# Maxima of a unit joined and turned in two rounds instead of three, in a two-layer attention and expert kernel

## The chip, the cores and the metric

The kernel runs on one core of one Trainium2 chip. The metric is the time on the device in microseconds; the median of three runs is given, and one further run was profiled. Smaller is better.

## What is computed

The input is 2048 tokens of 256 values and a context of 1601 rows of 192 values. Two layers each add a cross-attention and a feed-forward part with routed experts to the tokens. The change touches only the attention, which is in both layers:

```python
q = (x @ q_w + q_b).reshape(B, N, H, hd).transpose(0, 2, 1, 3)      # 16 heads of 16
attn = jnp.einsum('bhnd,bhmd->bhnm', q * scale, k)
attn = jax.nn.softmax(attn, axis=-1)
out = jnp.einsum('bhnm,bhmd->bhnd', attn, v)
out = out.transpose(0, 2, 1, 3).reshape(B, N, C)
return out @ proj_w + proj_b
```

## The kernel before

The attention of a layer is cut into 16 units: 4 blocks of 512 queries times 4 groups of 4 heads (heads 0 to 3 of the group). A unit walks through 13 tiles of 128 keys (`kt` 0 to 12). For every tile and head TensorE makes a score tile (`score`, L698: four matmuls side by side, 32 columns of the array each), ScalarE takes its exponential (`probabilities`, L1072), and TensorE multiplies the four heads' exponentials with the values (`weigh`, L714), one tile later; the last tile of a unit is weighed in `kt` 0 of the unit that follows.

The softmax needs the maximum of each query's scores beforehand. While a unit is worked on, the maxima of the next one are made: 64 items (`max_item`, L670 on TensorE, L1271 on VectorE), 16 for each head, spread over the tiles by the table `ITEMS`. Item 31 is in tile 6, item 47 in tile 9 and item 63 in tile 12, behind that tile's `weigh`. The maxima become three extra rows (96 to 98) of the stacked queries, so that a score comes out of TensorE with the maximum already taken off. That is done in rounds (`ROUNDS`), of which there are three: heads 0 and 1, head 2, head 3. A round is:

- VectorE joins the parts of the maxima (L1276), after a wait for its own last item;
- GpSimd splits the result into three bf16 parts by five small instructions, each after a wait for the one before (`max_parts`, L517 to L521);
- TensorE turns the parts into rows (`turn_max`, L681): four transposes for a head, all into the PSUM bank `MISC`, of which only column group 96 of the array is used, after a wait for the bank's last reader (`take_misc`) and for GpSimd;
- ScalarE copies one row set for each head from the bank into the stacked queries (`max_rows`, L1059).

Round 0 is turned at the end of tile 10 and copied in tile 11, round 1 at the end of tile 11 and in tile 12, round 2 in tile 0 of the unit it belongs to. ScalarE's order in a tile is exponentials 0 and 1, the copies, exponentials 2 and 3. In tile 0 TensorE's order is score 0, two items, score 1, one item, `weigh` of the tile before, `turn_max(2)`, two items, score 2, the wait for the copied row (L779), score 3, two items. Ahead of score 0 it waits for round 1's copy (L761).

Scores share three PSUM banks (`bank_of`): score 0, 1, 2, 3 of tile 0 lie in banks 0, 1, 2, 1. So score 1 of tile 1, which lies in bank 1 again, waits for the exponential of score 3 of tile 0 (L694). The items share three other banks, freed by VectorE (L666). Every engine has a queue of its own in program order; ScalarE, VectorE and GpSimd loop three times over four units in each layer, TensorE's program is written out. Ahead of the first unit of a layer its 64 items run alone (L822 to L829), with round 0 turned after item 44 and round 1 after item 60.

Of the kernel before, what the change touches and what calls it, by code (L numbers as in the profile page):

```python
# [51 lines left out]
def build_two_layers(nc, x, ctx_768, L0_xattn_q_w, L0_xattn_q_b, L0_xattn_kv_w, L0_xattn_kv_b,  # L52
# [37 lines left out]
    assert sum(map(sum, ITEMS)) == 64  # L90


    ROUNDS = [(0, 2), (2, 1), (3, 1)]
    ROUND_OF = [0, 0, 1, 2]
    NR = len(ROUNDS)

    def bank_of(n):
# [16 lines left out]
    with ExitStack() as ctx:  # L114
# [167 lines left out]
        s_mrow = sem("max_rows_written")  # L282
# [174 lines left out]
        def _(pool):  # L457
# [50 lines left out]
            def max_parts(r):  # L508

                pool.wait_ge(s_mm, mx_seen.next())  # L510
                k = 4 * ROUNDS[r][1]
                z8 = zero[:, 0:1].broadcast_to([P, k])
                mT_free.next()
                if mT_free.waits():
                    pool.wait_ge(s_mT, mT_free.now())
                m, a, b = (mwork[:, r, n, 0:k] for n in range(3))
                link(pool.tensor_tensor(mparts[:, r, 0:k, 0], z8, m, ALU.subtract))  # L517
                link(pool.tensor_tensor(a, m, mparts[:, r, 0:k, 0], ALU.add))
                link(pool.tensor_tensor(mparts[:, r, 0:k, 1], z8, a, ALU.subtract))
                link(pool.tensor_tensor(b, a, mparts[:, r, 0:k, 1], ALU.add))  # L520
                pool.tensor_tensor(mparts[:, r, 0:k, 2], z8, b, ALU.subtract).then_inc(s_mp, 1)  # L521
# [7 lines left out]
            for layer in range(2):  # L529

                for n in range(6 if layer == 0 else 8):
                    low_k(n)
                low_q()
                if layer == 0:
                    low_k(6)
                    low_k(7)
                    pool.wait_ge(s_w, NW)
                max_parts(0)
                add_bias(layer)
                max_parts(1)  # L540
                max_parts(2)
                with pool.Fori(0, QB - 1) as it:
                    turns = Turns(it, QB - 1, [(mine, 4 * 4 * NR), (qm_seen, NC), (mx_seen, 4 * NR), (mT_free, 4 * NR)])
                    for g in range(G):
                        if g == 1:
                            low_q()
                        for r in range(NR):
                            max_parts(r)
                    turns.close()
                for g in range(3):  # L550
                    for r in range(NR):
                        max_parts(r)
# [41 lines left out]
        def _(pe):  # L594
# [42 lines left out]
            norm_seen, qt_seen, xa_seen, mrow_seen, oTc_seen = (Count() for _ in range(5))  # L637
# [38 lines left out]
            def turn_max(r):  # L676
# [5 lines left out]
                ins.then_inc(s_mT, 1)  # L682
                mrow_seen.next(ROUNDS[r][1] - 1)
                leave_misc(s_mrow, mrow_seen)
# [61 lines left out]
            def unit(u, qb, g, nxt=None, first=False, prep=None, post=False):  # L746

                n = 0

                def items(place):  # L750
                    nonlocal n
                    if nxt is not None:
                        for _ in range(ITEMS[kt][place]):
                            max_item(nxt[0], nxt[1], n)
                            n += 1

                for kt in range(KT):
                    if kt == 0:
                        if nxt is not None and nxt[1] == 0:
                            pe.wait_ge(s_qstack, stack_seen.next(96))  # L760
                        pe.wait_ge(s_mrow, mrow_seen.now())  # L761
                    score(qb, g, kt, 0)
                    items(0)
                    score(qb, g, kt, 1)
                    items(1)
                    if kt > 0:
                        if nxt is None:
                            score(qb, g, kt, 2)
                        weigh(g, kt - 1, (KT * u + kt - 1) % 2)
                    else:  # L770
                        if not first:
                            weigh((g - 1) % G, KT - 1, (KT * u - 1) % 2)
                        turn_max(2)
                    items(2)
                    if kt == 0 or nxt is not None:
                        score(qb, g, kt, 2)
                    items(3)
                    if kt == 0:
                        pe.wait_ge(s_mrow, mrow_seen.now())  # L779
                    score(qb, g, kt, 3)  # L780
                    items(4)

                    if kt == 1 and not first:
                        turn_attn()
                    if kt in (4, 6) and prep is not None:
                        project_q(prep, (kt - 4) // 2)
                    if kt in (4, 5) and post:
                        turn_back(kt - 4)
                    if kt in (6, 8) and post:
                        project_out((kt - 6) // 2)  # L790
                    if kt in (10, 11) and nxt is not None:
                        turn_max(kt - 10)

            def first_queries(layer):

# [10 lines left out]
            def attention(layer):  # L806
                if layer == 0:
                    key_block(0, 6)
                    key_block(0, 7)
                pe.wait_ge(s_kt, NC * len(KB) * (layer + 1))  # L810
                for kt in range(*VTILES[layer]):
                    value_tile(layer, kt)
                pe.wait_ge(s_qt, qt_seen.now())
                turn_tokens(1)
                pe.wait_ge(s_v, KT * layer + VTILES[layer][1])
                turn_tokens(2)
                turn_tokens(3)
                pe.wait_ge(s_xT, 16 * layer + 8)
                pe.wait_ge(s_kstack[0], 96 * (layer + 1))
                pe.wait_ge(s_qstack, stack_seen.next(96))  # L820

                for n in range(64):  # L822
                    max_item(0, 0, n)
                    if n % 4 == 0 and n // 4 + VTILES[layer][1] < KT:
                        value_tile(layer, n // 4 + VTILES[layer][1])
                    if n == 44:
                        turn_max(0)
                    if n == 60:
                        turn_max(1)  # L829
                pe.wait_ge(s_v, KT * (layer + 1))  # L830
                pe.wait_ge(s_const, 3)
                pe.wait_ge(s_krows, 16 * (layer + 1))
                pe.wait_ge(s_kstack[1], 96 * (layer + 1))
                for u in range(G * QB):
                    qb, g = u // G, u % G
                    unit(u, qb, g, nxt=((u + 1) // G, (u + 1) % G) if u + 1 < G * QB else None, first=(u == 0),
                         prep=qb + 1 if g == 1 and qb < QB - 1 else None, post=(g == 0 and qb > 0))
                weigh(G - 1, KT - 1, (KT * G * QB - 1) % 2)

                if layer == 0:  # L840
                    key_block(1, 0)
                turn_attn()
                if layer == 0:
                    key_block(1, 1)
                turn_back(0)
                turn_back(1)
                project_out(0)
                project_out(1)
                if layer == 0:
                    for n in range(2, 7):  # L850
                        key_block(1, n)
                    take_misc()
                    key_block(1, 7)
# [104 lines left out]
            for e in range(E):  # L958
# [3 lines left out]
                for f in range(NF):  # L962
                    n = e * NF + f
# [28 lines left out]
        def _(act):  # L992
# [87 lines left out]
            def unit(layer, u, qb, g, nxt=None, first=False, prep=None, post=False):  # L1080
                for kt in range(KT):
                    par = (KT * u + kt) % 2
                    for j in range(2):
                        probabilities(kt, j, par)
                    if kt == 0:
                        max_rows(qb, g, 2)
                    if kt in (5, 7) and prep is not None:
                        high_q(layer, (kt - 5) // 2)
                    if kt in (6, 8) and prep is not None:
                        middle_q((kt - 6) // 2)  # L1090
                    if kt in (5, 6) and post:
                        copy_attn_T(kt - 5)
                    if kt in (11, 12) and nxt is not None:
                        max_rows(nxt[0], nxt[1], kt - 11)
                    for j in range(2, 4):
                        probabilities(kt, j, par)

            def attention(layer):
# [15 lines left out]
                act.activation(warm[:, :], zero[:, :], ACT.Exp).then_inc(s_act, 1)  # L1114
                copy_values(layer, VTILES[layer][1], KT)
                max_rows(0, 0, 0)
                max_rows(0, 0, 1)
                unit(layer, 0, 0, 0, nxt=(0, 1), first=True)
                with act.Fori(0, QB - 1) as it:
                    turns = Turns(it, QB - 1, [(qmm, NC), (qt_seen, NC), (qst, 48), (mT_seen, 4 * NR), (sc_seen, 208), (pv_free, 52), (o2, 2)])  # L1120
# [449 lines left out]
```

## Time and profile before

| | |
|---|---|
| median of 3 runs | 1855.24 us (1852.18 to 1855.34) |
| profiled execution: time | 1851.3 us |
| its span, first to last instruction | 1849.4 us |
| TensorE busy | 1667.7 us (90%) |
| VectorE busy | 1289.8 us (70%) |
| ScalarE busy | 1092.9 us (59%) |
| GpSimd busy | 247.2 us (13%) |
| mean granted TensorE clock | 0.925 |

The profile names a group of instructions by its line in the kernel and by engine: PE is TensorE's matmuls, DVE VectorE, ACT ScalarE, POOL GpSimd. Matmuls are pipelined, so that a matmul that is shown as 0.39 us long lets the next one start after about 0.22 us. A row of the timeline gives the start, the length of the merged instructions, their count, and in brackets how long the engine stood idle ahead of them and who ended that.

### The profile page before, as it was taken

Reading aid. Unit: us, or ns where it says so; the run is one execution under the profiler, and the core shown is the slowest. Engines: PE = TensorE matmul, PEld = TensorE weight load, DVE = VectorE, ACT = ScalarE, POOL = GpSimd, SP = SyncE. Lnnn points to the kernel's source line nnn. Section 1 sums busy time; section 2 is a strip of 40 time slices with the busy share of each in tenths; the row PEclk is TensorE's granted clock in tenths of the full one; section 3 lists DMA queues with packets and bytes.
Section 4 is the critical chain, followed back from the end, with each engine's and each line's share of the span. In section 5 each row is a group of like instructions: output and inputs, shape, how many; then the busy total and the mean of one; then the engine's idle time right before and its main releaser. Section 6 shows DMA issues by size and latency. Waiting matters only on the chain.

```text
span 1849.4 us, 51289 instructions
## 1 busy us (share of the span) xinstructions
PE 1667.7 (90%) x20396; PEld 787.6 (43%) x20396; DVE 1289.8 (70%) x2879; ACT 1092.9 (59%) x2058; POOL 247.2 (13%) x641
## 2 busy tenths in 40 slices
PE   6599999999999999747999999999999983599997
PEld 3233444344344443532434444443344432276765
DVE  5398997898889893545888979978898926522211
ACT  4147876777777778321677767877777871122121
POOL 4031000100100000102110001001000000123332
PEclk8579999999999999865899999999999996599999
DMA  8900300300030000662030003002100005034342
GB/s 186 138 10 19 37 3 3 53 3 2 20 36 2 2 2 2 111 93 23 2 51 5 2 3 53 2 3 44 12 2 3 2 2 204 23 75 131 91 115 23
DMA packets 52945, 73.65 MB, mean 40 GB/s; under 512 B 4106, under 2 KB 44689, under 8 KB 52562
## 3 DMA queue, kind: packets, MB, share of 16 engines
q1 hardware_dynamic: 46552, 61.90, 17.4%
q0 software_dynamic: 6144, 8.39, 2.6%
q8 instruction: 160, 2.62, 0.6%
q14 instruction: 89, 0.73, 0.1%
HBM read 50.62 MB, written 19.66 MB: 38 GB/s over the span
## 4 chain that ended last, share of the span: by engine, by line
PE 83%; DMA 5%; DVE 4%; issue 3%; ACT 3%; POOL 1%; SPq 1%; DVEq 0%; ACTq 0%; POOLq 0%
PE ps L698 21%; PE ps L714 20%; PE ps L670 20%; PE ps L967 6%; PE ps L986 6%; PE ps L652 2%; PE ps L739 2%; DMA query_stack<-q_parts_scratch 1%; PE ps L681 1%; DMA w_out<-in_L_xattn_Wo_dram 1%; PE ps L621 1%; DMA k_parts_scratch<-key_stack 1%; ACT probs_or_tokens L1072 1%; PE ps L724 1%; DMA q_parts_scratch<-parts 1%
## 5 line engine op out<-in xcount | busy, mean ns | idle before, releaser
L1271 DVE TENSOR_REDUCE max_of_chunks<-ps 128x1 f32<-128x401 f32 x2048 | 1042.0, 568 | 203.6 <-PE ps L670 176.0
L1072 ACT ACTIVATE probs_or_tokens<-ps 128x512 f32<-128x512 f32 (+1 forms) x1664 | 876.7, 598 | 271.7 <-PE ps L698 255.4
L670 PE MATMUL ps<-key_stack,query_stack 96*32 96x401 bf16 x8192 | 730.1, 350 | 43.6 <-DMA query_stack<-q_parts_scratch 28.0
L698 PE MATMUL ps<-query_stack,key_stack 99*32 99x512 bf16 x6528 | 653.9, 385 | 12.6 <-ACT probs_or_tokens L1072 6.3
L714 PE MATMUL ps<-probs_or_tokens,values_and_ones 128*32 128x512 f32 (+1 forms) x3328 | 447.9, 604 | 1.6 <-ACT probs_or_tokens L1072 1.4
L670 PEld LDWEIGHTS ps<-key_stack,query_stack 96*32 96x32 bf16 x8192 | 241.5, 96 | 390.2 <-DVE max_of_chunks L1271 248.0
L698 PEld LDWEIGHTS ps<-query_stack,key_stack 99*32 99x32 bf16 x6528 | 195.9, 97 | 282.4 <-ACT probs_or_tokens L1072 102.2
L517 POOL TENSOR_TENSOR max_parts<-zero_column,max_work 128x4 bf16<-128x4 f32 (+1 forms) x96 | 20.0, 208 | 990.9 <-DVE max_work L1276 990.9
L967 PE MATMUL ps<-query_stack,key_stack 128*128 128x512 f32 x256 | 115.8, 608 | 0.7 <-ACT query_stack L1182 0.7
L714 PEld LDWEIGHTS ps<-probs_or_tokens,values_and_ones 128*32 128x32 f32 (+1 forms) x3328 | 87.2, 110 | 67.5 <-ACT probs_or_tokens L1072 25.4
L1187 ACT ACTIVATE key_stack<-ps,bias_columns 128x512 f32<-128x512 f32 x64 | 44.0, 687 | 119.0 <-PE ps L967 119.0
L986 PE MATMUL ps<-key_stack 128*128 128x256 f32 x512 | 113.5, 380 | 0.0
L1059 ACT ACTIVATE query_stack<-ps 3x512 bf16 (+1 forms) x128 | 72.0, 585 | 57.4 <-PE ps L681 55.9
L986 PEld LDWEIGHTS ps<-key_stack 128*128 128x128 f32 x512 | 96.2, 190 | 13.4 <-issue 1.0
L1536 DVE TENSOR_TENSOR query_stack<-ps,query_stack 128x256 f32<-128x256 f32 x32 | 13.6, 425 | 118.4 <-PE ps L986 118.4
L967 PEld LDWEIGHTS ps<-query_stack,key_stack 128*128 128x128 f32 x256 | 49.2, 194 | 57.9 <-issue 56.5
L580 POOL DMA_INDIRECT out_dram<-query_stack,slot_tokens x32 | 50.3, 1572 | 153.0 <-DVE query_stack L1540 153.0
L1182 ACT ACTIVATE query_stack<-ps 128x512 f32<-128x512 f32 x16 | 8.8, 595 | 103.3 <-PE ps L954 103.3
L1509 DVE TENSOR_SCALAR values_and_ones<-iota_row,values_and_ones 128x128 bf16<-128x128 bf16 x128 | 22.4, 256 | 50.0 <-PE ps L939 50.0
L1283 DVE COPY attn_T<-ps 128x512 f32<-128x512 f32 x32 | 21.8, 682 | 44.8 <-PE ps L714 44.8
L652 PE MATMUL ps<-x_normed_T,w_query 128*128 128x512 f32 x64 | 37.1, 715 | 16.9 <-DMA w_out<-in_L_xattn_Wo_dram 16.1
L1032 ACT ACTIVATE values_and_ones<-ps 128x256 f32<-128x256 f32 (+1 forms) x26 | 9.7, 382 | 68.7 <-PE ps L621 68.7
(164 smaller groups left out, 917.8 us busy)
## 6 DMA issues: line engine op xcount, KB each, us to landing
key_stack<-in_L_ffn_W_dram SPq DMA_DIRECT2D x16, 1024.0 KB, 9.6
query_stack<-q_parts_scratch SPq DMA_DIRECT2D x48, 256.0 KB, 8.8
key_stack<-k_parts_scratch SPq DMA_DIRECT2D x24, 400.2 KB, 13.9
q_parts_scratch<-parts SPq DMA_DIRECT2D x24, 256.0 KB, 2.5
k_parts_scratch<-key_stack SPq DMA_DIRECT2D x4, 1200.8 KB, 10.0
x_resident<-in_x_dram SPq DMA_DIRECT2D x1, 2048.0 KB, 10.1
normed_tokens_scratch<-probs_or_tokens SPq DMA_DIRECT2D x4, 512.0 KB, 9.2
out_dram<-x_resident SPq DMA_DIRECT2D x1, 2048.0 KB, 11.7
```

Of the source, the lines that this page charges most:

```text
L580: pool.indirect_dma_start(out=out_rows, out_offset=bass.IndirectOffsetOnAxis(ap=ids[:, e, a:a + 1], axis=0), in_=og[s][:, a, :], in_offset ...
L652: ins = pe.matmul(ps[:, bank, :], wq[:, kc, c * P:(c + 1) * P], xT[:, kc, qb * 512:(qb + 1) * 512], start=(kc == 0), stop=(kc == NC - 1))
L670: ins = pe.matmul(ps[c0:c0 + COLS, bank, 0:MC], Qs[0:MAXROW, q0 + c0:q0 + c0 + COLS], ks[0:MAXROW, h, m0:m0 + MC], start=True, stop=True, ...
L698: ins = pe.matmul(ps[c0:c1, SCB + bank, :], ks[0:ROWS, h, kt * P + c0:kt * P + c1], Qs[0:ROWS, q0:q0 + 512], start=True, stop=True, tile_p ...
L714: ins = pe.matmul(ps[32 * j:32 * j + 32, PVB, :], vs[0:r, kt, 4 * g + j, :], probs[0:r, par, j, :], start=(kt == 0), stop=(kt == KT - 1), ...
L739: ins = pe.matmul(ps[:, MISC, (t % 2) * C:(t % 2 + 1) * C], oT[:, kc, t * P:(t + 1) * P], wo[:, kc, :], start=(kc == 0), stop=(kc == NC - 1))
L967: ins = pe.matmul(ps[:, 4 + n % 4, :], w1[s][:, kc, f * P:(f + 1) * P], xgT[:, kc, :], start=(kc == 0), stop=(kc == NC - 1))
L986: ins = pe.matmul(ps[:, a, 0:C], hid[:, f, a * P:(a + 1) * P], w2[s][:, f, :], start=(f == 0), stop=(f == NF - 1))
L1059: act.activation(Qs[MAXROW:ROWS, bass.ds(h0, 512)], ps[MAXROW:ROWS, MISC, :].bitcast(BF16)[:, j * 512:(j + 1) * 512], ACT.Copy).then_inc(s ...
L1072: act.activation(probs[0:r, par, j, :], ps[0:r, SCB + bank_of(4 * kt + j)[0], :], ACT.Exp, scale=SCALE).then_inc(s_exp, 1)
L1187: act.activation(hid[:, f, :], ps[:, 4 + (e * NF + f) % 4, :], ACT.Gelu, bias=b1c[:, e, f:f + 1]).then_inc(s_hid, 1)
L1271: dve.tensor_reduce(mpart[:, r, (n - first) // 4, n % 4:n % 4 + 1], ps[:, bank_of(n)[0], 0:MC], AX.X, ALU.max).then_inc(s_mx, 1)
```

## The change

There are two rounds instead of three: heads 0 and 1 as before, and heads 2 and 3 together, turned where the third round was turned. The second round's turn at the end of tile 11 and its copy in tile 12 are gone. In tile 0, TensorE's wait for the copied rows moves from ahead of score 3 to ahead of score 2, since head 2 now has its row from the same round.

```diff
-    ROUNDS = [(0, 2), (2, 1), (3, 1)]
-    ROUND_OF = [0, 0, 1, 2]
+    ROUNDS = [(0, 2), (2, 2)]
+    ROUND_OF = [0, 0, 1, 1]
...
                 max_parts(1)
-                max_parts(2)
...
-                        turn_max(2)
+                        turn_max(1)
                     items(2)
+                    if kt == 0:
+                        pe.wait_ge(s_mrow, mrow_seen.now())
                     if kt == 0 or nxt is not None:
                         score(qb, g, kt, 2)
                     items(3)
-                    if kt == 0:
-                        pe.wait_ge(s_mrow, mrow_seen.now())
                     score(qb, g, kt, 3)
...
-                    if kt in (10, 11) and nxt is not None:
-                        turn_max(kt - 10)
+                    if kt == 10 and nxt is not None:
+                        turn_max(0)
...
-                    if n == 60:
-                        turn_max(1)
...
                     if kt == 0:
-                        max_rows(qb, g, 2)
+                        max_rows(qb, g, 1)
...
-                    if kt in (11, 12) and nxt is not None:
-                        max_rows(nxt[0], nxt[1], kt - 11)
+                    if kt == 11 and nxt is not None:
+                        max_rows(nxt[0], nxt[1], 0)
...
-                max_rows(0, 0, 1)
```

## Rows read from the trace of the kernel before

**Rows 1.** The page: span, busy time, and the chain by engine.

```profile
span 1849.4 us, 51289 instructions
PE 1667.7 (90%) x20396; PEld 787.6 (43%) x20396; DVE 1289.8 (70%) x2879; ACT 1092.9 (59%) x2058; POOL 247.2 (13%) x641
PE 83%; DMA 5%; DVE 4%; issue 3%; ACT 3%; POOL 1%; SPq 1%; DVEq 0%; ACTq 0%; POOLq 0%
```

**Rows 2.** Groups by shape, VectorE and GpSimd: count | busy us, mean ns | idle before.

```profile
L1276 DVE TENSOR_REDUCE max_work<-max_of_chunks 128x4 f32<-128x16 f32 x64 | 10.9, 170 | 2.2
L1276 DVE TENSOR_REDUCE max_work<-max_of_chunks 128x8 f32<-128x32 f32 x32 | 6.0, 186 | 1.1
...
L517 POOL TENSOR_TENSOR max_parts<-zero_column,max_work 128x8 bf16<-128x8 f32 x32 | 6.7, 209 | 547.9 <-DVE max_work L1276 547.9
```

**Rows 3.** Timeline of ScalarE at a unit's start: start, length, instructions, count, idle before.

```profile
231.45 0.59 ACT L1059 ACTIVATE query_stack<-ps 3x512 bf16 x1 [0.54 <-PE ps L681]
232.06 2.21 ACT L1072 ACTIVATE probs_or_tokens<-ps 128x512 f32<-128x512 f32 x4
```

**Rows 4.** Timeline of TensorE in the same tile 0 and the next.

```profile
230.94 0.22 PE L681 MATMUL ps<-identity_bf,max_parts 128*3 128x128 bf16 x1
...
231.00 0.33 PE L681 MATMUL ps<-identity_bf,max_parts 128*3 128x128 bf16 x3
...
231.50 0.38 PE L698 MATMUL ps<-query_stack,key_stack 99*32 99x512 bf16 x1
232.09 0.40 PE L698 MATMUL ps<-query_stack,key_stack 99*32 99x512 bf16 x4 [0.21 <-ACT query_stack L1059]
...
233.20 0.40 PE L698 MATMUL ps<-query_stack,key_stack 99*32 99x512 bf16 x4
```

**Rows 5.** The chain that ended last, from 230 to 234 us.

```profile
231.45 0.60 ACT query_stack L1059
```

**Rows 6.** Timelines of VectorE and GpSimd ahead of that turn.

```profile
229.22 0.17 DVE L1276 TENSOR_REDUCE max_work<-max_of_chunks 128x4 f32<-128x16 f32 x1
...
230.59 0.20 POOL L521 TENSOR_TENSOR max_parts<-zero_column,max_work 128x4 bf16<-128x4 f32 x1
```

**Rows 7.** Timeline of ScalarE in tiles 11 and 12 of the next unit.

```profile
261.85 1.07 ACT L1059 ACTIVATE query_stack<-ps 3x512 bf16 x2
262.95 2.04 ACT L1072 ACTIVATE probs_or_tokens<-ps 128x512 f32<-128x512 f32 x4
265.01 0.59 ACT L1059 ACTIVATE query_stack<-ps 3x512 bf16 x1
265.63 1.56 ACT L1072 ACTIVATE probs_or_tokens<-ps 65x512 f32<-65x512 f32 x3
```

**Rows 8.** Timeline of TensorE in the same stretch.

```profile
263.02 0.22 PE L681 MATMUL ps<-identity_bf,max_parts 128*3 128x128 bf16 x1
...
263.60 0.39 PE L698 MATMUL ps<-query_stack,key_stack 99*32 99x512 bf16 x3
...
264.08 1.07 PE L714 MATMUL ps<-probs_or_tokens,values_and_ones 128*32 128x512 f32 x8
```

**Rows 9.** Timeline of VectorE from tile 9 to tile 11 of that unit.

```profile
256.66 0.17 DVE L1276 TENSOR_REDUCE max_work<-max_of_chunks 128x4 f32<-128x16 f32 x1
...
260.84 0.57 DVE L1271 TENSOR_REDUCE max_of_chunks<-ps 128x1 f32<-128x401 f32 x1 [0.38 <-PE ps L670]
```

**Rows 10.** Timelines of ScalarE and TensorE where the loops turn back.

```profile
311.90 0.59 ACT L1059 ACTIVATE query_stack<-ps 3x512 bf16 x1
...
312.53 0.52 PE L670 MATMUL ps<-key_stack,query_stack 96*32 96x401 bf16 x8 [2.12 <-DVE max_of_chunks L1271]
312.88 0.61 PE L698 MATMUL ps<-query_stack,key_stack 99*32 99x512 bf16 x8
```

**Rows 11.** Timeline of ScalarE in tile 0 of the first unit.

```profile
117.42 0.59 ACT L1059 ACTIVATE query_stack<-ps 3x512 bf16<-3x512 bf16 x1 [0.93 <-PE ps L681]
```

**Rows 12.** Stretch after it: us, busy us (count) by engine, granted clock, DMA.

```profile
314.00:317.30 3.30, 3.30 (x32) 1.09 (x28) 2.03 (x4) 1.60 (x3) 0.00 (x0) 0.50 0.00 0
```

## The prediction

> **What bounds the kernel now.** I read the page first: TensorE is busy for 90% of the span and carries 83% of the chain that ended last [rows 1]. The loops over the 32 units therefore cost what TensorE's queue costs, with the stalls in it. So the question isn't what the change saves on VectorE and GpSimd, but which stalls of TensorE it shortens or lengthens. Three views answer that: the timeline of each engine around the start of a unit, where the last round is turned [rows 3, 4, 6]; the same for tiles 11 and 12, where the middle round is turned and copied [rows 7, 8]; and the chain between 230 and 234 us. In that chain stands, among TensorE's work, one piece of ScalarE: the copy of the row, 0.60 us [rows 5]. It is the place where a serial hand-over through three engines is on the path, and the change makes just this hand-over longer.
>
> **The serial piece today.** All times are of one unit's start; the timeline shows the same pattern, within some hundredths from turn to copy, at 26 of the 32 starts. GpSimd's last split ends at 230.79 [rows 6], the first transpose starts 0.15 us later, at 230.94. The other three follow at a pitch of (0.33 - 0.22) / 2 = 0.055 us, so the last starts at 231.11 [rows 4]. The copy starts at 231.45, 0.34 us behind it, and ends at 232.04 [rows 3]. Score 3 starts at 232.09, 0.05 us after that. Score 2 waited for none of this: its last matmul started at 231.50 [rows 4], and its exponential starts right behind the copy, at 232.06; that of score 3 follows at the pitch of the run, (2.21 - 0.60) / 3 = 0.5 us or a little less, so at 232.55, and ends at 233.14. Score 1 of tile 1 starts at 233.20 [rows 4]. Its bank is the one that this exponential frees, and 0.05 us is what a release takes here. So what passes the delay on is ScalarE's exponential of score 3, not TensorE's own queue.
>
> **The same piece after the change, step by step.**
> - The join reads eight columns instead of four: 186 against 170 ns; GpSimd's steps of eight take 209 ns where those of four take 0.20 to 0.21 us [rows 2, 6]. Together 0.02 us.
> - Eight transposes instead of four: 4 x 0.055 = 0.22 us. The last starts at 231.35.
> - The copies start 0.34 us later, at 231.69. Two of them take 1.07 us where one takes 0.59 [rows 7]: they end at 232.76.
> - Now score 2 waits for them: 232.81, where the wait ended before for score 3 only. Its exponential starts 0.46 us later (232.09 to 232.55 for score 3 above), at 233.27, that of score 3 another 0.48 us later, at 233.75; it ends at 234.34, and score 1 of tile 1 starts at 234.40 instead of 233.20.
>
> That is 1.2 us per unit: 0.02 join and split, 0.22 transposes, 0.48 copy, and 0.48 because the first exponential after the copies no longer has a finished score waiting. Queued behind TensorE's moved wait are score 2, score 3, two items and all of tile 1; VectorE waits for the items, ScalarE for the scores. Only the two items stand between the turn and the wait, and at 0.52 - 0.35 = 0.17 us each [rows 10] they are through far ahead of 232.81.
>
> **What is taken away in tiles 11 and 12, and why I cost it at nothing.** Four transposes (0.22 us) and a wait for the bank go from the end of tile 11. The turn starts at 263.02, just after round 0's copies end (261.85 + 1.07 = 262.92), so TensorE does stand there for about 0.2 us [rows 7, 8]. But score 1 of tile 12 needs the bank that exponential 2 of tile 11 frees. That one is the first of the run from 262.95 and ends at 263.54; the score starts at 263.60. The `weigh` at 264.08 needs the second of the run, which ends near 264.03. ScalarE runs there without a break and isn't touched by the turn, so the time saved ahead of it is waited for again. Item 63 stands behind that `weigh`; its reduction starts the chain of join and split, and with that the turn's time is fixed. The copy in tile 12 (265.01, 0.59 us) sits where ScalarE would wait for score 2 of that tile anyway: the exponential starts at 265.63 with it, and no earlier than about 265.6 without, since that score starts when the `weigh` is through (264.08 + 1.07 = 265.15) and an exponential comes 0.46 us behind its score. And the turn comes 0.15 us behind GpSimd's end, not behind the `weigh`. Bound from the other side: if all of the 0.2 us of stall and the 0.22 us of transposes came back, a unit would cost 0.8 instead of 1.2 us.
>
> The join of head 2 and its five splits go too. The join costs VectorE some 0.3 us of its queue (0.17 us and the drain ahead of it), but VectorE waits for TensorE for 0.38 us a little later [rows 9]; where VectorE sets no pace, this is worth nothing.
>
> A rule of the Trainium skill speaks for the change: "VectorE: DVE Perf Modes", section "The TRN2 errata — SBUF-src ops pay a fixed extra latency per instruction", says that every instruction with a source in SBUF pays a fixed latency, so that few large ones beat many small ones. The rows agree on the cost itself (twice the columns for 16 ns more); it would make this change a gain only if these instructions set the pace.
>
> **The other units.** In four of the 32, ScalarE and VectorE come late from turning their loops back: VectorE's reductions held TensorE for 2.12 us, and score 2 starts at 312.88 while the copy started at 311.90 [rows 10]. With two copies the rows are there at 311.90 + 1.07 + 0.05 = 313.02: 0.14 us. The bounds for each are 0 and 1.2; I take 0.15, in all 0.6. In the two first units ScalarE waits for the turn too, 0.93 us [rows 11]; they lose the 1.2 us, but in the stretch of items ahead of them VectorE sets the pace, and there the join (0.3 us) and the turn in it (about 0.2) do come back: 0.7 each, 1.4 in all. The last unit of each layer, without items, has the same chain and is among the 26.
>
> **The sum.** 26 x 1.2 = 31.2, plus 0.6, plus 1.4: 33 us. On the profiled execution (span 1849.4, time 1851.3) this gives 1884.3. The median of the runs is 3.9 us above that execution, so the forecast is 1855.2 + 33.2 = 1888.4 us, 1.8% more. A change under about 0.2% (3.7 us) can't be told from none here.
>
> **Rivals.**
> - Half is absorbed: the gap of ScalarE is caught up behind the unit's start, or the stalls of tile 11 do come back, and a unit pays only for the second copy, 0.5 us. For it: TensorE itself would be only 0.9 us late (score 3 at 233.03 instead of 232.09), and ScalarE is busy for 59% only. Against it: the waits for exponentials at 233.20, 263.60 and 264.08 fit to 0.05 us. Time: 26 x 0.5 + 1 = 14, so 1869. Chance 0.13.
> - The clock falls: after the stall of 2.12 us at 312.53, the granted clock was 0.50 (1.2 GHz) from 314.0 to 317.3, with TensorE busy throughout [rows 12]. The new stall is about 232.81 - 231.7 = 1.1 us, half of that one, and a second of 0.4 us follows. If it brought the clock down in half of the 26 units, each fall would cost at most half of 3.3 us, say 1.4: 18 us more, 1906. Chance 0.12.
> - Faster: VectorE's queue is the real pace, and the chain only shows TensorE because the two go in step. Then each unit gets back the join's 0.2 to 0.3 us and the turn's 0.2 us in tile 11, and the longer hand-over is hidden behind VectorE's backlog at the unit's start (the reductions and the copy of attn_T). It decides if that backlog lasts more than 1.2 us beyond 232.8: 32 x 0.25 = 8 us less, 1847. Against it: VectorE is at 70%, and TensorE waited at 232.09 for ScalarE. Chance 0.05.
> - No difference: the gain in tiles 11 and 12 is as large as the loss, say 0.6 each, since both are the same transposes and copies in another place. Time 1855. It needs ScalarE's run from 262.95 to be the limiter and to shift, which it has no reason to. Chance 0.05.
>
> **Chances.** The forecast has 0.65. Faster 0.05, same 0.05, slower 0.90. The range goes from 1868, where half is absorbed, to 1903, with clock falls in some units and half of the unknown costs added.
>
> **What the profile would show.** L1059 in pairs of 1.07 us in tile 0, starting 0.22 to 0.24 us later behind the first transpose; score 2 starting 0.05 us behind them; ScalarE waiting about 0.45 us for score 2; score 1 of tile 1 about 3.5 us behind the first transpose instead of 2.26; distance from unit to unit 1.2 us longer, and tile 12's `weigh` at the same distance from round 0's copies as now. I am wrong if tiles 11 and 12 get shorter, if the clock falls below 1 at units' starts, or if score 1 of tile 1 doesn't wait.

## The result and the profile after

The changed kernel takes 1886.66 us (median of four runs, 1885.43 to 1889.12), the kernel before 1853.71 us beside it: a ratio of 1.018, 95% interval 1.016 to 1.020, slower by 33 us. The forecast was 1888.4 us, 1.8% more. The profiled execution took 1886.06 us, its span is 1884.3 us.

The page of the changed kernel, the lines of [rows 1]:

```profile
span 1884.3 us, 50858 instructions
...
PE 1674.3 (89%) x20396; PEld 788.3 (42%) x20396; DVE 1287.2 (68%) x2847; ACT 1091.0 (58%) x2058; POOL 214.3 (11%) x481
...
PE 75%; ACT 8%; issue 6%; DMA 6%; DVE 4%; POOL 1%; SPq 1%; ACTq 0%; DVEq 0%; POOLq 0%
```

VectorE has 32 instructions less and GpSimd 160, as the change says, and neither matters. TensorE has the same 20396 matmuls. What grew is ScalarE's share of the chain, from 3% to 8%, and "issue" from 3% to 6%; TensorE's own fell from 83% to 75%.

ScalarE and TensorE in tile 0 of the same unit as [rows 3, 4] (L1056 is the copy, L1069 the exponential, L680 the turn, L697 the score). Columns: start, length, instructions, count, idle before:

```profile
238.92 1.07 ACT L1056 ACTIVATE query_stack<-ps 3x512 bf16 x2 [0.83 <-PE ps L680]
240.50 1.57 ACT L1069 ACTIVATE probs_or_tokens<-ps 128x512 f32<-128x512 f32 x3 [0.50 <-PE ps L697]
```

```profile
238.19 0.44 PE L680 MATMUL ps<-identity_bf,max_parts 128*3 128x128 bf16 x5
...
238.46 0.33 PE L680 MATMUL ps<-identity_bf,max_parts 128*3 128x128 bf16 x3
...
240.05 0.61 PE L697 MATMUL ps<-query_stack,key_stack 99*32 99x512 bf16 x8 [0.91 <-ACT query_stack L1056]
...
241.64 0.40 PE L697 MATMUL ps<-query_stack,key_stack 99*32 99x512 bf16 x4 [0.24 <-ACT probs_or_tokens L1069]
```

The eight transposes run from 238.19 to a last start at 238.46 + 2 x 0.055 = 238.57. The copies start 0.35 us later, last 1.07 us, score 2 starts 0.06 us behind them and its exponential 0.45 us later, after 0.50 us in which ScalarE had nothing to do. Score 1 of tile 1 starts at 241.64, 3.45 us behind the first transpose; before, it was 2.26 us (233.20 - 230.94, [rows 4]). That is 1.19 us for the 1.18 us that the steps from the turn on gave.

The chain of the changed kernel from 238 to 242 us, to be held against [rows 5] (start, length, what):

```profile
239.42 0.58 ACT query_stack L1056
...
240.05 0.43 PE ps L697 x4
...
240.50 0.04 ACT probs_or_tokens L1069
...
240.99 0.60 ACT probs_or_tokens L1069
...
241.64 0.39 PE ps L697
```

Second copy, score 2, its exponential, that of score 3, score 1 of tile 1: the chain passes through ScalarE three times where it passed through once.

In the timeline of VectorE and GpSimd ahead of the turn, the join and the last split (L1272, L521) answer to [rows 6]:

```profile
236.44 0.19 DVE L1272 TENSOR_REDUCE max_work<-max_of_chunks 128x8 f32<-128x32 f32 x1
...
237.84 0.21 POOL L521 TENSOR_TENSOR max_parts<-zero_column,max_work 128x8 bf16<-128x8 f32 x1
```

From the join's start to the last split's end it is 1.61 us, before 1.57 (229.22 to 230.79).

Tiles 11 and 12, ScalarE and TensorE, the lines of [rows 7, 8] (L713 is the weigh):

```profile
270.28 1.07 ACT L1056 ACTIVATE query_stack<-ps 3x512 bf16 x2
271.38 2.05 ACT L1069 ACTIVATE probs_or_tokens<-ps 128x512 f32<-128x512 f32 x4
274.00 1.08 ACT L1069 ACTIVATE probs_or_tokens<-ps 65x512 f32<-65x512 f32 x2 [0.58 <-PE ps L697]
```

```profile
272.03 0.39 PE L697 MATMUL ps<-query_stack,key_stack 99*32 99x512 bf16 x3 [0.18 <-ACT probs_or_tokens L1069]
...
272.51 1.06 PE L713 MATMUL ps<-probs_or_tokens,values_and_ones 128*32 128x512 f32 x8
```

The turn and the copy are gone, and TensorE waits for the exponential instead (0.18 us), just as ScalarE waits for the score (0.58 us) where the copy was. From round 0's copies to the weigh it is 2.23 us in both kernels (261.85 to 264.08, 270.28 to 272.51). Ahead of them nothing was won back either, though the join of head 2 is gone there: from the first transpose of the unit to round 0's copies it is 30.91 us before (230.94 to 261.85) and 32.09 after (238.19 to 270.28), 1.18 us more, as it was at score 1 of tile 1.

As a measure of a unit I take the distance between two copies of attn_T, one in each unit. The kernel before and then the changed one, at the same two units:

```profile
232.51 0.68 DVE L1283 COPY attn_T<-ps 128x512 f32<-128x512 f32 x1
269.26 0.68 DVE L1283 COPY attn_T<-ps 128x512 f32<-128x512 f32 x1
```

```profile
239.98 0.68 DVE L1279 COPY attn_T<-ps 128x512 f32<-128x512 f32 x1
277.94 0.68 DVE L1279 COPY attn_T<-ps 128x512 f32<-128x512 f32 x1
```

36.76 us became 37.96 (unrounded starts). The copy of attn_T comes just ahead of the late scores of its unit, so a distance holds the hand-over of the unit with which it begins.

### The profile page after: what moved, and what is told of

It is laid out like the page before. It is cut to its first block, busy times and chain, and to the rows that moved or that the text cites. A ratio compares the mean times of both kernels' runs of the same rounds, so it can differ in the third digit from the quotient of the medians.

```text
span 1884.3 us, 50858 instructions
## 1 busy us (share of the span) xinstructions
PE 1674.3 (89%) x20396; PEld 788.3 (42%) x20396; DVE 1287.2 (68%) x2847; ACT 1091.0 (58%) x2058; POOL 214.3 (11%) x481
## 4 chain that ended last, share of the span: by engine, by line
PE 75%; ACT 8%; issue 6%; DMA 6%; DVE 4%; POOL 1%; SPq 1%; ACTq 0%; DVEq 0%; POOLq 0%
PE ps L713 19%; PE ps L697 18%; PE ps L669 17%; PE ps L964 6%; PE ps L983 6%; ACT probs_or_tokens L1069 4%; ACT query_stack L1056 3%; PE ps L651 2%; PE ps L738 2%; DVE max_of_chunks L1267 1%; DMA w_out<-in_L_xattn_Wo_dram 1%; DMA query_stack<-q_parts_scratch 1%; DMA k_parts_scratch<-key_stack 1%; PE ps L620 1%; PE ps L723 1%
## 5 line engine op out<-in xcount | busy, mean ns | idle before, releaser
L1267 DVE TENSOR_REDUCE max_of_chunks<-ps 128x1 f32<-128x401 f32 x2048 | 1042.1, 568 | 235.8 <-PE ps L669 205.9
L1069 ACT ACTIVATE probs_or_tokens<-ps 128x512 f32<-128x512 f32 (+1 forms) x1664 | 877.1, 598 | 315.1 <-PE ps L697 300.8
L669 PE MATMUL ps<-key_stack,query_stack 96*32 96x401 bf16 x8192 | 737.9, 351 | 35.5 <-DMA query_stack<-q_parts_scratch 26.1
L697 PE MATMUL ps<-query_stack,key_stack 99*32 99x512 bf16 x6528 | 635.9, 386 | 46.3 <-ACT query_stack L1056 25.1
L713 PE MATMUL ps<-probs_or_tokens,values_and_ones 128*32 128x512 f32 (+1 forms) x3328 | 450.8, 608 | 1.6 <-ACT probs_or_tokens L1069 1.4
L697 PEld LDWEIGHTS ps<-query_stack,key_stack 99*32 99x32 bf16 x6528 | 189.5, 97 | 307.6 <-ACT probs_or_tokens L1069 116.1
L517 POOL TENSOR_TENSOR max_parts<-zero_column,max_work 128x8 bf16<-128x8 f32 x64 | 13.3, 208 | 1059.5 <-DVE max_work L1272 1059.5
L713 PEld LDWEIGHTS ps<-probs_or_tokens,values_and_ones 128*32 128x32 f32 (+1 forms) x3328 | 87.2, 110 | 69.7 <-ACT probs_or_tokens L1069 25.4
L1056 ACT ACTIVATE query_stack<-ps 3x512 bf16 (+1 forms) x128 | 68.6, 582 | 51.4 <-PE ps L680 50.6
L631 PE MATMUL ps<-identity,probs_or_tokens 128*128 128x128 f32 x128 | 25.6, 376 | 27.5 <-DVE probs_or_tokens L1241 26.6
```

Source lines behind the costliest of these rows:

```text
L669: ins = pe.matmul(ps[c0:c0 + COLS, bank, 0:MC], Qs[0:MAXROW, q0 + c0:q0 + c0 + COLS], ks[0:MAXROW, h, m0:m0 + MC], start=True, stop=True, ...
L697: ins = pe.matmul(ps[c0:c1, SCB + bank, :], ks[0:ROWS, h, kt * P + c0:kt * P + c1], Qs[0:ROWS, q0:q0 + 512], start=True, stop=True, tile_p ...
L713: ins = pe.matmul(ps[32 * j:32 * j + 32, PVB, :], vs[0:r, kt, 4 * g + j, :], probs[0:r, par, j, :], start=(kt == 0), stop=(kt == KT - 1), ...
L1056: act.activation(Qs[MAXROW:ROWS, bass.ds(h0, 512)], ps[MAXROW:ROWS, MISC, :].bitcast(BF16)[:, j * 512:(j + 1) * 512], ACT.Copy).then_inc(s ...
L1069: act.activation(probs[0:r, par, j, :], ps[0:r, SCB + bank_of(4 * kt + j)[0], :], ACT.Exp, scale=SCALE).then_inc(s_exp, 1)
L1267: dve.tensor_reduce(mpart[:, r, (n - first) // 4, n % 4:n % 4 + 1], ps[:, bank_of(n)[0], 0:MC], AX.X, ALU.max).then_inc(s_mx, 1)
```

## The experiments

Each row below is one run with its own timed rounds. "Distance" is that between those two copies, read from one profiled execution of each kernel; it repeats in the regular units, those away from the turns of the loops and the ends of a layer. "Total" is the ratio to the kernel before, with its 95% interval.

| run | distance, us | total |
|---|---|---|
| before | 36.76 | 1 |
| changed | 37.96 | 1.018 (1.016 to 1.020) |
| e1, split wait | 37.48 | 1.008 (1.006 to 1.011) |
| e2, one copy more | 37.16 | 1.007 (1.004 to 1.009) |
| e3, four transposes more | 36.98 | 1.006 (1.004 to 1.008) |
| e4, wait ahead of score 2 | 37.24 | 1.009 (1.007 to 1.012) |
| e5, unused middle round | 37.96 | 1.015 (1.013 to 1.017) |
| e6, turn ahead of weigh | 36.72 | 0.995 (0.994 to 0.997) |
| e7, two rounds ahead of weigh | 37.62 | 1.010 (1.009 to 1.012) |
| e9, e6's table only | 36.89 | 1.000 (0.998 to 1.002) |
| e10, items later too | 37.14 | 1.004 (1.003 to 1.006) |
| e12, other score banks | 37.85 | 1.019 (1.016 to 1.022) |

### The three terms, each alone on the kernel before

**e2, the second copy.**

```diff
                 act.wait_ge(s_mT, mT_seen.next())
+                if r == 2:
+                    act.activation(spare[MAXROW:ROWS, :], ps[MAXROW:ROWS, MISC, :].bitcast(BF16)[:, 0:512], ACT.Copy)
```

> The kernel before, with three rounds, and one unused copy of the same three rows (into a spare tile) ahead of round 2's copy in tile 0. It prices the second copy by itself. Theory: 0.48 us in each of 26 units, score 1 of tile 1 about 2.74 us behind the first transpose instead of 2.26, in all 13 us, 0.7% above before. Rival (ScalarE at 59% busy has room for it): no difference, within 0.2%.

Distance +0.40 us, total +0.7%. ScalarE's lines (L1059 the unused copy, L1062 the real one):

```profile
235.55 0.59 ACT L1059 ACTIVATE spare_rows<-ps 3x512 bf16<-3x512 bf16 x1 [0.44 <-PE ps L682]
236.05 0.57 ACT L1062 ACTIVATE query_stack<-ps 3x512 bf16 x1
```

The copy costs its pitch of 0.5 us, but the pair starts 0.08 us sooner behind the turn than the single copy did (more on that at the end): 0.4 in all. In two units outside the loops, where the copy's address is fixed in both kernels, the distance grew by 0.46 and 0.48 us (36.61 to 37.07, 35.30 to 35.78). The rival, that ScalarE has room at 59% busy, falls.

**e3, the transposes.**

```diff
+                if r == 2:
+                    for n in range(4):
+                        pe.transpose(rowsT[:, (4 + n) * P:(5 + n) * P], identb[:, 0:3], identb[:, :])
                 for n in range(4 * ROUNDS[r][1]):
```

> The kernel before, with four unused transposes (of a constant) ahead of round 2's four in tile 0. It prices the transposes by themselves. Theory: 4 x 0.055 = 0.22 us in each of 26 units, 2.48 us from the first transpose to score 1 of tile 1, 6 us in all, 0.3% above before. Rival (they run in column group 96 alone beside the items of the other groups, and are hidden): no difference.

Distance +0.22 us, as the term said. The copy starts 0.73 us behind the first of the eight:

```profile
234.43 0.38 PE L682 MATMUL ps<-identity_bf 128*3 128x128 bf16 x4
234.65 0.22 PE L684 MATMUL ps<-identity_bf,max_parts 128*3 128x128 bf16 x1
```

```profile
235.16 0.59 ACT L1062 ACTIVATE query_stack<-ps 3x512 bf16 x1 [0.77 <-PE ps L684]
```

That they use only one column group hides nothing: the copy waits for them. The total, +0.6%, is above the 0.3% expected, and the interval excludes it. The distances explain 26 x 0.22 = 6 of the 10 us; where the rest lies wasn't settled.

**e4, the moved wait.**

```diff
                     items(2)
+                    if kt == 0:
+                        pe.wait_ge(s_mrow, mrow_seen.now())
                     if kt == 0 or nxt is not None:
                         score(qb, g, kt, 2)
                     items(3)
-                    if kt == 0:
-                        pe.wait_ge(s_mrow, mrow_seen.now())
```

> The kernel before, with three rounds and one copy, and only the wait for it moved from ahead of score 3 to ahead of score 2. It prices the moved wait. Theory: the exponential of score 2 no longer starts right behind the copy but 0.46 us after its score, and that of score 3 behind it: 0.48 us in each of 26 units, 2.74 us from the first transpose to score 1 of tile 1, 13 us in all, 0.7% above before. Rival (the delay is handed on by TensorE's own queue, which loses only one score of 0.22 us): 6 us, 0.3%.

Distance +0.48 us. ScalarE's lines:

```profile
234.48 0.59 ACT L1059 ACTIVATE query_stack<-ps 3x512 bf16 x1 [0.53 <-PE ps L681]
235.58 2.19 ACT L1072 ACTIVATE probs_or_tokens<-ps 128x512 f32<-128x512 f32 x4 [0.51 <-PE ps L698]
```

The 0.51 us ahead of the exponential is the whole cost; with the wait ahead of score 3 the gap was nil [rows 3]. The rival, 0.22 us for a score in TensorE's queue, would have given 36.98. The total, +0.9%, has 0.7% at the edge of its interval.

The three distances add up to 0.40 + 0.22 + 0.48 = 1.10 of the 1.20 us. The join and the splits have 0.04, and the 0.08 us by which e2's pair started sooner belongs to the copy in the changed kernel: with both it is 1.22.

### The changed kernel with one step undone

**e1, the wait split.** Score 2 waits for the first copy only:

```diff
                     if kt == 0:
-                        pe.wait_ge(s_mrow, mrow_seen.now())
+                        pe.wait_ge(s_mrow, mrow_seen.now() - 1)
                     if kt == 0 or nxt is not None:
                         score(qb, g, kt, 2)
                     items(3)
+                    if kt == 0:
+                        pe.wait_ge(s_mrow, mrow_seen.now())
```

> The changed kernel, but in tile 0 score 2 waits for the first of the two copies only and score 3 for both. Theory (a serial hand-over turn, copies, score, exponential is on the path): the first copy ends 0.59 us after its start and the second 1.07 us; score 2 then starts about 0.48 us earlier, its exponential right behind the second copy, and score 1 of tile 1 comes about 3.0 us behind the first transpose instead of 3.45. 26 units x 0.46 = 12 us less than the changed kernel: 1.1% above the kernel before instead of 1.8%. Rival (the loss is elsewhere, for instance in the missing round of tiles 11 and 12, or in the clock): the same time as the changed kernel, 1.8% above.

The exponentials follow the copies without a gap, and score 2 is there in time:

```profile
236.26 1.07 ACT L1058 ACTIVATE query_stack<-ps 3x512 bf16 x2 [0.85 <-PE ps L680]
237.36 2.21 ACT L1071 ACTIVATE probs_or_tokens<-ps 128x512 f32<-128x512 f32 x4
```

Distance 37.48, 0.48 us less, 1871.2 us in all. The rival falls. The total came out 3 us better than forecast; in the profiled execution the last units of the layers make up for that (below).

**e5, the middle round put back without use** (in the changed kernel, with semaphores of its own):

```diff
+                    if kt == 11 and nxt is not None:
+                        take_misc()
+                        for m in range(4):
+                            ins = pe.transpose(ps[MAXROW:ROWS, MISC, :].bitcast(BF16)[:, m * P:(m + 1) * P], identb[:, 0:3], identb[:, :])
+                        ins.then_inc(s_uT, 1)
...
+                    if kt == 12 and nxt is not None:
+                        act.wait_ge(s_uT, uT_seen.next())
+                        act.activation(spare[MAXROW:ROWS, :], ps[MAXROW:ROWS, MISC, :].bitcast(BF16)[:, 0:512], ACT.Copy).then_inc(s_uc, 1)
```

> The changed kernel with what it took out of tiles 11 and 12 put back without use: the wait for the bank and four transposes of a constant at the end of tile 11, and one copy of the rows into a spare tile in tile 12. It tests the term that was costed at nothing. Theory: both lie in waits for ScalarE's exponentials, so nothing changes, at most 0.05 us in a unit: the distance between units stays 37.96 us, 1.8% above before. Rival (the middle round's removal did bring something, and the loss at the unit's start is larger than the net): 0.4 us or more in a unit, 12 us, 2.4% above before or more.

```profile
270.94 1.07 ACT L1066 ACTIVATE query_stack<-ps 3x512 bf16 x2
272.04 2.04 ACT L1079 ACTIVATE probs_or_tokens<-ps 128x512 f32<-128x512 f32 x4
274.10 0.59 ACT L1104 ACTIVATE spare_rows<-ps 3x512 bf16<-3x512 bf16 x1
274.72 1.56 ACT L1079 ACTIVATE probs_or_tokens<-ps 65x512 f32<-65x512 f32 x3
```

```profile
273.17 1.06 PE L716 MATMUL ps<-probs_or_tokens,values_and_ones 128*32 128x512 f32 x8
```

The copy is back at 274.10 and the distance is 37.96, to the hundredth; the weigh comes 2.23 us behind the copies for the third time. So what the change took from TensorE and ScalarE in tiles 11 and 12 was worth nothing. The join of head 2 and its splits were not put back here. The total is even a little lower than the changed kernel's, which this edit can't explain. In the profiled executions one unit makes most of the difference: it took 42.9 us in the changed kernel, with a stall of TensorE of 3.2 us in it (of the kind shown at the end), and 38.4 in e5.

**e12, other banks.** The irregular reuse of a score bank goes from the unit's start to tile 3 (`score_bank` in `score` and `probabilities`):

```diff
+    def score_bank(n):
+        m = 12
+        if n < m + 4:
+            return (1 if n == m + 3 else n % 3), (2 if n == m + 3 else 3)
+        return (n - m - 4) % 3, {m + 4: 4, m + 5: 2, m + 6: 4}.get(n, 3)
```

> The changed kernel with the one irregular reuse of a score bank moved from the unit's start to tile 3, so that score 1 of tile 1 waits for the exponential of score 2 instead of that of score 3. It tests what hands the delay on. Theory: score 1 of tile 1 comes 3.0 us behind the first transpose instead of 3.45; in tile 4 the reuse costs up to 0.33 us, since no weigh lies between the two scores of a bank there; the distance between regular units goes from 37.96 to about 37.85 us, the total stays within 0.3% of the changed kernel, 1.6% above before. Rival (TensorE's own queue hands the delay on, and the bank has no part in it): 3.45 us as it was, and the cost in tile 4 on top, 2.2% above before.

```profile
238.55 0.44 PE L686 MATMUL ps<-identity_bf,max_parts 128*3 128x128 bf16 x5
...
240.41 0.61 PE L703 MATMUL ps<-query_stack,key_stack 99*32 99x512 bf16 x8 [0.91 <-ACT query_stack L1062]
...
241.59 0.39 PE L703 MATMUL ps<-query_stack,key_stack 99*32 99x512 bf16 x4
242.00 1.07 PE L719 MATMUL ps<-probs_or_tokens,values_and_ones 128*32 128x512 f32 x8
```

Score 1 of tile 1 comes 3.04 us behind the turn instead of 3.45, though score 2 (240.41) is as late as ever: for this score the bank did hand on the last 0.4 us. The unit gets only half of that. The weigh of tile 0 needs all four exponentials of its tile, and with the bank out of the way it waits for that of score 3 itself: it starts at 242.00, 0.06 us behind that exponential's end, 3.45 us behind the turn instead of 3.67 (241.86 in the changed kernel). The exponentials that follow are 0.20 us earlier, and from tile 4 on 0.13. The distance is 37.85, as expected, but by two misses that cancel: 0.20 won instead of 0.45, and 0.07 lost in tile 4 instead of 0.33. The total, 1.019, can't be told from the changed kernel.

### A better place for the turn

**e6.** Three rounds, the turn ahead of the weigh, one item from tile 12 to tile 10:

```diff
-    ITEMS = [... (1, 1, 1, 1, 0), (1, 2, 1, 1, 1), (1, 1, 1, 0, 0)]
+    ITEMS = [... (1, 1, 1, 1, 1), (1, 2, 1, 1, 1), (1, 1, 0, 0, 0)]
...
+                        turn_max(2)
                         if not first:
                             weigh((g - 1) % G, KT - 1, (KT * u - 1) % 2)
-                        turn_max(2)
```

> The kernel before, three rounds, with the turn of round 2 ahead of the last tile's weigh in tile 0 instead of behind it, and one item moved from tile 12 to tile 10, so that GpSimd's splits end in time. Theory: the weigh (0.86 us) now covers the hand-over; the copy follows ScalarE's exponential 1 without a wait, score 3 no longer waits, and what is late next is the exponential of score 2, whose score stands behind the weigh and two items. Each unit gains 0.2 us: 6 us, 0.3% below before. Rival (the turn's own 0.22 us ahead of the weigh delays it as much as is gained): no difference.

```profile
232.94 1.55 ACT L1072 ACTIVATE probs_or_tokens<-ps 65x512 f32<-65x512 f32 x3
234.52 0.59 ACT L1059 ACTIVATE query_stack<-ps 3x512 bf16 x1
235.36 1.72 ACT L1072 ACTIVATE probs_or_tokens<-ps 128x512 f32<-128x512 f32 x3 [0.25 <-PE ps L698]
```

1846.3 us, ratio 0.995 (0.994 to 0.997): half a per cent below the kernel before. ScalarE no longer waits for the turn (0.54 us before, [rows 3]); it waits 0.25 us for score 2. But a regular unit gained only 0.04 us instead of the 0.2 expected. The last units gained more (29.72 to 29.12 us), and so did the places where the loops turn back: the two distances that such a place touches, taken together, are shorter by 2.2, 0.2, 0.6 and 0.5 us. How much of the latter is the edit's wasn't settled.

**e9, the table of e6 alone.**

> The kernel before, three rounds, with only the table of e6: one item moved from tile 12 to tile 10, the turn left behind the weigh. It takes e6 apart. Theory: tile 10 is paced by TensorE (0.17 us more there) and tile 12 by ScalarE's exponentials (nothing back), and the turn is gated by the weigh instead of by GpSimd (0.05 us earlier), so the distance between regular units grows by 0.1 to 0.2 us, 0.2% in all; the turn's place alone is then worth 0.2 to 0.3 us a unit. Rival (the earlier item is what helps in e6): 0.3% below before.

Distance +0.13 us, total 1.000: the turn's place gave 0.17 us in a unit and the item in tile 10 took 0.13 back. The rival, that the earlier item is what helps, falls for the regular units and for the total.

**e10, items moved to tile 1 as well** (tile 0 `(2, 1, 0, 0, 2)`, tile 1 `(1, 1, 1, 2, 1)`).

> The kernel before, three rounds, turn of round 2 ahead of the weigh, and the two items between turn and score 2 moved to tile 1, so that score 2 follows the weigh at once. Theory: the exponentials of scores 2 and 3 come 0.5 us earlier than in the kernel before, score 1 of tile 1 with them: 30 units x 0.5 = 15 us, 0.8% below before. Rival (VectorE, which gets no items for a while and six in tile 1, becomes the one that TensorE waits for): no gain.

A miss: distance +0.38, total +0.4%. Its rival was right, as TensorE's timeline shows:

```profile
236.06 0.40 PE L698 MATMUL ps<-query_stack,key_stack 99*32 99x512 bf16 x4 [0.18 <-ACT query_stack L1059]
...
237.31 0.35 PE L670 MATMUL ps<-key_stack,query_stack 96*32 96x401 bf16 x4 [0.29 <-DVE max_of_chunks L1271]
```

VectorE stood idle for 1.18 us, copied attn_T (0.69 us) and stood idle for another 0.29. The items then came one right behind the other, and VectorE, at 0.5 us each, held TensorE's next item, and with it score 1.

**e7, two rounds in the same frame as e10.**

> The changed kernel, two rounds, with the turn ahead of the weigh and the items of tiles 0, 1, 10 and 12 placed as in the run with three rounds beside it (e10). Theory: the weigh covers the transposes, but two copies (1.07 us) in ScalarE's queue still stand ahead of score 2 and its exponential: 0.85 us in a unit more than the same with three rounds, and 0.3 us more than the kernel before, 0.5% above before. Rival (once the turn is early enough the merged round costs nothing): level with e10.

```profile
237.78 1.07 ACT L1056 ACTIVATE query_stack<-ps 3x512 bf16 x2
239.36 2.24 ACT L1069 ACTIVATE probs_or_tokens<-ps 128x512 f32<-128x512 f32 x4 [0.51 <-PE ps L697]
```

Distance 0.48 us above e10, total 0.6% above it. Here the turn is early, ScalarE doesn't wait for it, and the merged round still costs: the second copy and the exponential without a finished score. It is less than the 0.85 us expected, because VectorE holds up score 1 in e10 but costs nearly nothing in e7: there the exponential of score 3 would have held it anyway, until about 239.36 + 0.5 + 0.6 = 240.46. In neither place of the turn that was tried are two rounds level with three.

## Where the prediction was right, and where it wasn't

- **Join and split, 0.02 us.** Measured 0.04 (1.61 against 1.57 us). Right in kind.
- **Transposes, 0.22 us.** Right: the changed kernel and e3.
- **Second copy, 0.48 us.** Right for the pair (1.07 against 0.59 us). Alone in e2 it was 0.40, and 0.46 to 0.48 outside the loops.
- **Moved wait, 0.48 us.** Right: 0.50 us of idle time on ScalarE, e4 +0.48, e1 -0.48. A slip in the working had no effect: (2.21 - 0.60) / 3 is 0.54, not a little under 0.5, since that run also holds two exponentials of tile 1; the step between the two of tile 0 is 0.49 us (240.50 to 240.99 in the changed kernel).
- **The exponential of score 3 hands the delay on, not TensorE's own queue.** Right, but for the last part only, and the bank is not the sole way. TensorE's queue by itself is 0.93 us late (score 3 starts 2.08 us behind the first transpose instead of 1.15). Without the bank (e12) the unit lost 0.2 us less than 1.19, and even then the weigh waited for that exponential.
- **Tiles 11 and 12 at nothing.** Right: same 2.23 us, and e5. The join of head 2 brought nothing either, by the 1.18 us above.
- **Loops turning back, 0.15 us each.** Not settled. The distance that leads up to such a unit holds the hand-over of the regular unit ahead of it, and its own is in the next, so two distances have to be taken together. By the forecast a pair grows by 1.20 + 0.15 = 1.35 us. Three of the four pairs grew by 1.1 us (87.27 to 88.35 us at the first, where TensorE's wait for VectorE behind the turn shrank from 2.12 to 1.83 us). The second in time grew by 3.0 (86.90 to 89.88); there the granted clock was 0.50 from 487.4 to 494.0 us, for twice as long as in the kernel before (474.4 to 477.8). In e5, with the same tile 0, that pair is 88.22. So the term is nearer to nothing than to the 1.2 us of a regular unit, and what the clock does there changes from run to run.
- **The last units as regular ones, 1.2 us.** Wrong in size: 29.72 became 32.57 us in one layer and 32.56 in the other, 2.85 us. Here the rival of the falling clock came true, in 2 of the 26 units, and with it one of the signs that the prediction had named for being wrong. After the turn in the last unit of layer 0, first in the changed kernel, then in e5 (stretches: us, busy us (count) of PE, PEld, DVE, ACT, POOL, granted clock, DMA share, GB/s):

```profile
726.00:729.60 3.60, 1.68 (x31) 0.69 (x32) 0.66 (x1) 2.66 (x6) 0.00 (x0) 1.00 0.00 0
729.80:733.00 3.20, 3.20 (x20) 1.02 (x16) 0.06 (x1) 1.47 (x3) 0.00 (x0) 0.50 0.00 0
```

```profile
724.60:728.20 3.60, 1.68 (x30) 0.69 (x30) 0.62 (x1) 2.75 (x6) 0.00 (x0) 1.00 0.00 0
728.40:731.60 3.20, 3.20 (x40) 1.20 (x36) 1.60 (x6) 2.67 (x6) 0.00 (x0) 1.00 0.03 5
```

Without items, TensorE was busy for 1.68 of 3.6 us around the longer wait. In the changed kernel the granted clock then was 0.50, 1.2 GHz. In e5, whose tile 0 is the same, it stayed at 1.00 after just as much work, and the distance was 30.92: 1.20 us above the 29.72 of the kernel before. So the last unit costs what was forecast while the clock stays up, and the fall costs 1.65 us on top. In layer 1 of e5 the clock fell, and the distance was 33.37. In the executions of e2 and e4 it fell in one last unit and not in the other (30.21 and 31.45 us; 30.20 and 31.84). In the kernel before, where TensorE was busy for 2.45 of the 3.4 us from 706.8, it fell in neither, nor in e1 (twice 30.51), which makes up e1's 3 us. The longer wait alone doesn't decide it; what does was not looked into. In the 24 regular units of the changed kernel the clock never fell after the turn, as forecast.
- **First units, 0.7 us each.** Not settled. In the profiled runs the first attn_T copy came 5.2 us later (159.5 instead of 154.3), the stretch between the layers was 3.6 us longer and the tail 3.3 us shorter. From 116 to 125 us the granted clock was 1.00 in the kernel before and 0.50 in the changed one, so that much of the 5.2 us belongs to the clock. Over the twelve profiled kernels the first copy comes at 159.3 us in mean for the five with two rounds (157.8 to 160.2) and at 156.9 for the seven with three (154.3 to 158.0). That points to more than 0.7 us, but the two groups overlap.
- **The sum.** 33.2 us forecast, 33.0 measured between the medians, 34.9 between the spans. The agreement to 0.2 us is luck: the 30 distances between attn_T copies grew by 29.3 us where the steps for them gave 31.8. The falls of the clock in the last units (2 x 1.65 us) and the longer one at a turn of a loop (about 1.8) were not in the sum. Against them, two units had stalls of TensorE in the kernel before (3.68 and 1.35 us) that they lack after: their distances went from 42.09 to 39.07 and from 38.35 to 37.96 instead of growing by 1.2. The rest lies outside these distances.
- **The other rivals.** Half absorbed: fell, each delay arrives in full. Faster, with VectorE as the real pace: fell, VectorE had 32 instructions less, stood idle ahead of its items for 235.8 us instead of 203.6, and the time still grew. No difference: fell with tiles 11 and 12. The rule of the Trainium skill that the prediction cites ("VectorE: DVE Perf Modes", section "The TRN2 errata — SBUF-src ops pay a fixed extra latency per instruction"), by which few large instructions beat many small ones, held for the instructions themselves, 186 ns for a join of eight columns against 170 for four, but not for the time.

## What to carry to other kernels

Batching small steps pays only if the steps set the pace. Where they are the links of a hand-over between engines, a batch makes everyone wait for its last part. Ask of each part when it was ready by itself and who was covered while the other part was on its way: here head 2's row had been finished in a gap that cost nothing, and the merge moved it into the one place without cover, and also took away the finished score with which ScalarE had filled that place. To find the price, follow the hand-over until something that was late anyway takes over; here it went through two exponentials and what waited for the second of them, the bank and the weigh, which took it from 0.9 to 1.2 us.

## What the runs showed of the hardware

- **An address computed behind a wait.** Inside the loops the copy starts 0.34 us behind the last transpose, in units outside them 0.25 us (633.52 to 633.77). In the chain of the kernel before there stands a piece of ScalarE's sequencer between the turn and the copy:

```profile
231.36 0.05 ACTq L1059
231.41 0.05 issue
231.45 0.60 ACT query_stack L1059
```

In the loops the copy's address depends on the loop's counter. In e2 the first copy has a fixed address and starts 0.26 us behind the last transpose; the register work of the second no longer shows, which gives the 0.08 us. Where the address was fixed before as well, e2 cost 0.46 to 0.48 us instead of 0.40. It suggests that addresses be computed ahead of a wait on the path; that wasn't tried.

- **A stall of TensorE that moves between executions.** In the kernel before, with all compute engines idle:

```profile
975.36 0.35 PE L670 MATMUL ps<-key_stack,query_stack 96*32 96x401 bf16 x3 [3.68 <-issue]
```

The stall doesn't come alone: from 976.2 to 979.5 us the granted clock was 0.50. The distance there was 42.1 us, 5.3 more than that of a regular unit; the same unit took 39.1 in the changed kernel and 37.0 in e3. Some of them recur in the same unit (41.7 us for one late in layer 1, 42.9 in the changed kernel, with a stall of 3.3 and 3.2 us), others don't; what causes them was not looked into. For effects below 0.3% the distances between regular units told more than the totals.
